# Query, key and value from operands split in two parts, packed in two halves; a negative identity; a bf16 bias

**Profiler page.** How to read it: one execution, slowest core, us unless ns; L and a number is a source line. 1 busy time by engine, 2 the same in 40 slices (tenths; PEclk the granted TensorE clock), 3 DMA queues, 4 the chain that set the end, 5 groups by cost and what they waited for, 6 DMA issues and landing times. The chain is left out here.

```text
span 1293.5 us, 22968 instructions
## 1 busy us (share of the span) xinstructions
PE 1194.3 (92%) x7336; PEld 1075.4 (83%) x7336; DVE 921.2 (71%) x1346; ACT 529.3 (41%) x1614; POOL 872.8 (67%) x849
## 2 busy tenths in 40 slices
PE   5879999999999999999999987159999999999996
PEld 4668888888888888888888876159999999999995
DVE  2699999999999999999999995134444444444441
ACT  0434445444544454444544442123433343334331
POOL 1166789889898998988889898524444445444542
PEclk9989999999999999999999998669999999999998
DMA  9584020220211202112020000448777777777770
GB/s 293 213 142 165 1 96 24 92 99 14 99 47 68 99 13 99 59 56 99 14 101 14 13 16 14 159 160 264 228 258 250 262 241 256 251 256 245 253 255 11
DMA packets 71998, 171.36 MB, mean 132 GB/s; under 512 B 23727, under 2 KB 45468, under 8 KB 67314
## 3 DMA queue, kind: packets, MB, share of 16 engines
q1 hardware_dynamic: 62034, 150.85, 35.9%
q0 software_dynamic: 9888, 19.54, 4.4%
HBM read 142.42 MB, written 31.68 MB: 135 GB/s over the span
## 5 line engine op out<-in xcount | busy, mean ns | idle before, releaser
L739 POOL TENSOR_TENSOR at_av_prod<-at_weight,at_qv 128x1536 f32<-128x1536 f32 x196 | 438.8, 2259 | 64.2 <-PE at_p_yT L481 63.0
L568 DVE TENSOR_TENSOR at_qk_prod<-at_qv,at_p_k 128x2304 f32<-128x2304 f32 x98 | 250.0, 2551 | 25.6 <-ACT at_qv L540 20.1
L604 DVE TENSOR_REDUCE at_score<-at_qk_prod 128x288 f32<-128x2304 f32 x98 | 249.3, 2544 | 0.1
L926 POOL DMA_INDIRECT out<-experts_y_out,experts_token x108 | 109.6, 1015 | 182.4 <-DVE experts_y_out L973 180.3
L992 ACT ACTIVATE experts_hT<-experts_p_he,w 128x384 f32<-128x384 f32 x216 | 125.7, 582 | 230.8 <-PE experts_p_he L1018 225.0
L426 PE MATMUL at_p_h<-WT,x_sb 128*128 128x196 f32 x1176 | 217.1, 335 | 2.9 <-ACT at_unread L521 2.2
L1031 PE MATMUL experts_p_oe<-w,experts_hT 128*128 128x192 f32 x1296 | 216.6, 326 | 0.0
L481 PE MATMUL at_p_yT<-ident,at_av_prod 128*128 128x128 f32 x1764 | 212.1, 275 | 3.4 <-POOL at_av_prod L739 3.4
L1031 PEld LDWEIGHTS experts_p_oe<-w,experts_hT 128*128 128x128 f32 x1296 | 209.8, 190 | 0.0
L481 PEld LDWEIGHTS at_p_yT<-ident,at_av_prod 128*128 128x128 f32 x1764 | 201.7, 142 | 6.0 <-POOL at_av_prod L739 3.8
L1018 PE MATMUL experts_p_he<-experts_xn_part,w_part 128*128 128x384 f32 x1080 | 200.3, 343 | 1.8 <-DVE experts_xn_part L961 1.8
(11 more groups left out here) (126 smaller groups left out, 1428.5 us busy)
## 6 DMA issues: line engine op xcount, KB each, us to landing
w_part<-w_part SPq DMA_DIRECT2D x36, 1536.0 KB, 6.6
x_sb<-xT SPq DMA_DIRECT2D x84, 448.0 KB, 6.2
w<-w_rows SPq DMA_DIRECT2D x36, 675.0 KB, 3.9
experts_x_in<-rows SPq DMA_DIRECT2D x36, 288.0 KB, 3.3
experts_x_in<-rows SPq DMA_DIRECT2D x36, 103.5 KB, 3.0
w_part<-at_w_high SPq DMA_DIRECT2D x4, 768.0 KB, 4.9
w_part<-w SPq DMA_DIRECT2D x4, 768.0 KB, 6.8
w_rows<-w SPq DMA_DIRECT2D x4, 576.0 KB, 13.8
```

The costliest lines, as they stand in the source:

```text
L568: nc.vector.tensor_tensor(qk_prod[:].rearrange("p (h k f) -> p h k f", h=HEADS, k=HEADS), q.broadcast_to([128, HEADS, HEADS, DV]), k.broad ...
L604: nc.vector.reduce_sum(score[t.parity][:, t.two * HEADS:(t.two + 1) * HEADS] .rearrange("p h k s -> p (h k s)"), qk_prod[:].rearrange("p ( ...
L739: last = nc.gpsimd.tensor_tensor(piece.rearrange("p (k h d) -> p k h d", k=HEADS, h=h1 - h0), w[:, :, h0:h1].broadcast_to(shape), v.unsque ...
L926: nc.gpsimd.indirect_dma_start(out, bass.IndirectOffsetOnAxis(ap=token[u][:, i:i + 1], axis=0), y_out[u][:, i, :], None, bounds_check=N - ...
```

**Timings so far.**

| quantity | value |
|---|---|
| median of 3 runs | 1294.1 us (1293.87 to 1294.1) |
| profiled execution, its time / its span | 1295.7 us / 1293.5 us |
| busy: PE / DVE / POOL / ACT | 92% / 71% / 67% / 41% of the span |
| granted TensorE clock, mean | 0.970 |
| largest group, GpSimd: `at_av_prod` | 438.8 us |
| VectorE: `at_qk_prod` / `at_score` | 250.0 / 249.3 us |
| TensorE: `at_p_h` / `at_p_yT` / `at_p_qv` | 217.1 / 212.1 / 148.7 us |

**Computes.**

```python
tokens = einsum('npd,hd->nph', patches, W) + b        # 12544 tokens, 768 -> 192
x = layernorm(tokens)
q, k, v = split(x @ W_attn.T, 3)                      # 192 -> 576; 12 heads, 2 x 8 features each
# for every token: attention of its 12 heads over its 12 heads, twice (o1, o2)
y = (o1 - lam_full * o2) * (1.0 - LAMBDA_INIT)
h = tokens + y @ W_out.T
expert = argmax(softmax(layernorm(h) @ gate_w + gate_b - gate_center))
h = h + (gelu(layernorm(h) @ w1[expert] + b1[expert]) @ w2[expert] + b2[expert])
```

**Patch.** Weights and normalized tokens are each split into an upper part and a rest, both of type `F32R`. Tokens are transposed into PSUM; ScalarE copies that out as the upper part; a matmul with a negative identity subtracts this copy in PSUM, and what is left is copied as the low part. The 192 features take two rows of 128 partitions, the second holding 64 features twice. Five products (`QKV_JOBS`) times two halves of 288 columns give query with half the keys, and value with the other half, in one pair of PSUM banks that all ten matmuls now need free. The bias is the sum of three bf16 rows of a 96-row matmul. The normalization is one step earlier, and TensorE's and ScalarE's orders in a step differ.

```diff
+QKV_PIECES = ((0, 0, QKV_HALF), (QKV_HALF, QKV_HALF + KD, D), (QKV_HALF + D, QKV_HALF, KD))
...
+QKV_JOBS = ((0, 0, 0), (1, 0, 0), (0, 0, 1), (0, 1, 2), (1, 1, 2))
...
-        LOADS = 16 * 17
+        LOADS = 16 * 16
...
-                sp.dma_start(c["bias"][:, 0:D], a["tok_b"].unsqueeze(0)).then_inc(loaded, 16)
-                sp.dma_start(c["WqkvT"][:], a["W_attnT"].rearrange("(k p) f -> p k f", k=ND)).then_inc(loaded, 16)
+                sp.dma_start(bias[:, 0:D], a["tok_b"].partition_broadcast(KD)).then_inc(loaded, 16)
+                for dst, src in ((c["Wqkv"][:, 0, :], a["W_attnT"][0:128, :]), (c["Wqkv"][0:KB, 1, :], a["W_attnT"][128:D, :]),
+                                 (c["Wqkv"][KB:128, 1, :], a["W_attnT"][128:D, :])):
+                    sp.dma_start(dst, src).then_inc(c["qkv_loaded"], 16)
...
+                nc.gpsimd.memset(c["bias"][:], 0.0).then_inc(bias_zero, 1)
+                nc.gpsimd.tensor_scalar(c["neg_ident"][:], c["ident"][:], -1.0, None, ALU.mult).then_inc(made, 1)
...
-                nc.vector.tensor_copy(c["bias"][:, D:DG], p_fold[0:1, at:at + E]).then_inc(made, 1)
+                nc.vector.tensor_copy(bias[:, D:DG], p_fold[0:KD, at:at + E]).then_inc(bias_step, 1)
+
+
+                dve.wait_ge(bias_zero, 1)
+                dve.wait_ge(bias_step, 1)
+                nc.vector.tensor_copy(c["bias"][0:1, :], bias[0:1, :]).then_inc(made, 1)
+                nc.vector.tensor_copy(piece[0][:], bias[:]).then_inc(bias_step, 1)
+                dve.wait_ge(bias_step, 2)
+                nc.vector.tensor_tensor(less[0][:], bias[:], piece[0][:], ALU.subtract).then_inc(bias_step, 1)
+                dve.wait_ge(bias_step, 3)
+                nc.vector.tensor_copy(c["bias"][32:33, :], less[0][32:33, :]).then_inc(made, 1)
+                nc.vector.tensor_copy(piece[1][:], less[0][:]).then_inc(bias_step, 1)
+                dve.wait_ge(bias_step, 4)
+                nc.vector.tensor_tensor(less[1][:], less[0][:], piece[1][:], ALU.subtract).then_inc(bias_step, 1)
+                dve.wait_ge(bias_step, 5)
+                nc.vector.tensor_copy(c["bias"][64:65, :], less[1][64:65, :]).then_inc(made, 1)
...
+    XN_AT = 2
...
-        xn = [sb(f"xn{i}", [128, D]) for i in range(2)]
+        xn = [sb(f"xn{i}", [128, D + KB]) for i in range(2)]
...
+        w_qkv_upper = qk_prod[:, 0:2 * 3 * D].rearrange("p (k f) -> p k f", k=2)
...
-        xT = sb("xT", [KD, ND, 128])
+        xT = sb("xT", [128, 3, 128], F32R)
+        w_qkv = [sb(f"w_qkv{part}", [128, 2, 3 * D], F32R) for part in range(2)]
...
-        p_xT = ps("p_xT", [KD, ND, 256])
-        p_qv = ps("p_qv", [128, 512])
-        p_k = ps("p_k", [128, 512])
+        p_xT = ps("p_xT", [128, 2, 256])
+        p_qkv = ps("p_qkv", [128, 2, 512])
...
@@ -417,6 +448,15 @@
             @block.tensor
             def _(pe):
                 def step(i, u):
+                    t = At(i, u, NORM_AT)
+                    if t.there:
+                        pe.wait_ge(xn_done, t.tile + 1)
+                        wait(pe, low_copied, 2 * t.tile)
+                        for k in range(2):
+                            mm = nc.tensor.matmul(p_xT[:, 0, k * 128:(k + 1) * 128], xn[t.two][:, k * 128:(k + 1) * 128],
+                                                  c["ident"][:], is_transpose=True, start=k == 0, stop=False,
+                                                  skip_group_check=True)
+                        mm.then_inc(xt_done, 1)
                     t = At(i, u, PATCH_AT)
                     if t.there:
                         if t.slot == 0:
@@ -429,11 +469,10 @@
                         mm.then_inc(patch_done, 1)
                     t = At(i, u, NORM_AT)
                     if t.there:
-                        pe.wait_ge(xn_done, t.tile + 1)
-                        wait(pe, xt_copied, t.tile)
-                        for k in range(ND):
-                            mm = nc.tensor.transpose(p_xT[:, k, 0:128], xn[t.two][:, k * KD:(k + 1) * KD], c["ident"][:])
-                        mm.then_inc(xt_done, 1)
+
+                        pe.wait_ge(xt_copied, t.tile + 1)
+                        nc.tensor.matmul(p_xT[:, 0, :].rearrange("p (x n) -> p x n", x=2), c["neg_ident"][:], xT[:, 0:3:2, :],
+                                         start=False, stop=True, skip_group_check=True).then_inc(less_xt_done, 1)
...
                         mm.then_inc(out_done, 1)
+                    t = At(i, u, SUM_AT)
...
+                        pe.wait_ge(av_done, t.tile + 1)
+                        wait(pe, yt_copied, t.tile)
+                        for k, pieces in ((0, HEADS), (1, HEADS // 2)):
+                            for n in range(pieces):
+                                at = (k * HEADS + n) * 128
+                                mm = nc.tensor.matmul(p_yT[:, k, 0:128], av_prod[t.two][:, at:at + 128],
+                                                      c["ident"][:], is_transpose=True,
+                                                      start=n == 0, stop=n == pieces - 1)
+                        mm.then_inc(yt_done, 1)
...
                     t = At(i, u, QKV_AT)
                     if t.there:
-                        pe.wait_ge(xt_copied, t.tile + 1)
+                        if t.tile == 0:
+                            pe.wait_ge(qkv_high, 1)
+                            pe.wait_ge(qkv_low, len(QKV_PIECES))
+                        pe.wait_ge(low_copied, 2 * (t.tile + 1))
                         wait(pe, qkv_copied, t.tile)
-                        for k in range(ND):
-                            nc.tensor.matmul(p_qv[:, 0:2 * D].rearrange("p (x f) -> p x f", x=2), xT[:, k, :],
-                                             c["WqkvT"][:, k, :].rearrange("p (x f) -> p x f", x=3)[:, 0:3:2, :],
-                                             start=k == 0, stop=k == ND - 1)
                         wait(pe, qk_done, t.tile)
-                        for k in range(ND):
-                            mm = nc.tensor.matmul(p_k[:, 0:D], xT[:, k, :], c["WqkvT"][:, k, D:2 * D],
-                                                  start=k == 0, stop=k == ND - 1)
+                        for n, (wp, k, xp) in enumerate(QKV_JOBS):
+                            for half in range(2):
+                                mm = nc.tensor.matmul(p_qkv[:, half, 0:QKV_HALF], xT[:, xp, :],
+                                                      w_qkv[wp][:, k, half * QKV_HALF:(half + 1) * QKV_HALF],
+                                                      start=n == 0, stop=n == len(QKV_JOBS) - 1)
                         mm.then_inc(qkv_done, 1)
-                    t = At(i, u, SUM_AT)
...
             @block.scalar
             def _(act):
+                act.wait_ge(qkv_masked, len(QKV_PIECES))
+                nc.scalar.copy(w_qkv[0][:], w_qkv_upper).then_inc(qkv_high, 1)
+
                 def step(i, u):
+                    t = At(i, u, NORM_AT)
+                    if t.there:
+                        act.wait_ge(xt_done, t.tile + 1)
+                        wait(act, qkv_done, t.tile)
+                        nc.scalar.copy(xT[:, 0:3:2, :], p_xT[:, 0, :].rearrange("p (x n) -> p x n", x=2)).then_inc(xt_copied, 1)
                     t = At(i, u, PROB_AT)
                     if t.there and not t.two:
                         act.wait_ge(less_done, t.pair + 1)
                         nc.scalar.activation(score[t.parity][:], score[t.parity][:], ACT.Exp, scale=SCALE)\
                             .then_inc(exp_done, 1)
+                    t = At(i, u, PATCH_AT)
+                    if t.there:
+                        act.wait_ge(patch_done, t.tile + 1)
+                        wait(act, h1_done, t.tile - STEPS + 1)
+                        wait(act, xn_done, t.tile - STEPS + 1)
+                        nc.scalar.copy(h0_sb[t.u][:], p_h[:, 0:DG]).then_inc(h0_done, 1)
                     t = At(i, u, NORM_AT)
                     if t.there:
-
-                        act.wait_ge(shift_done, t.pair + 1)
-                        wait(act, xt_done, t.tile - 1)
-                        nc.scalar.activation(xn[t.two][:], h0_sb[t.u][:, 0:D], ACT.Identity, bias=shift[:, t.one],
-                                             scale=rstd[:, t.one]).then_inc(xn_done, 1)
-                    t = At(i, u, NORM_AT)
-                    if t.there:
-                        act.wait_ge(xt_done, t.tile + 1)
-                        wait(act, qkv_done, t.tile)
-                        nc.scalar.copy(xT[:], p_xT[:, :, 0:128]).then_inc(xt_copied, 1)
+                        act.wait_ge(less_xt_done, t.tile + 1)
+                        nc.scalar.copy(xT[:, 1, :], p_xT[:, 0, 0:128]).then_inc(low_copied, 1)
+                        nc.scalar.copy(xT[KB:128, 2, :], p_xT[KB:128, 0, 128:256]).then_inc(low_copied, 1)
+                    t = At(i, u, PATCH_AT)
+                    if t.there:
```

(97 more changed lines are left out.)

**Predicted.** TensorE bounds the step at 7.50 us; the change cuts it to 6.58, so VectorE limits at 7.18. Some 92 steps save 0.32 us each, 29 us, less 1 to 2 us preparation: 1267 us, range 1257 to 1283.

**After the run.** Change in run time: +5.3%.

The changed kernel takes 1363.2 us (median of 4 runs, 1361.06 to 1364.91), against 1294.1 before: 1.0526 times the time, 95% interval 1.0505 to 1.0546. It is slower by 69 us, where 27 us less was forecast.

A forecast was written before the change was run, and what follows sets the result against it.

The forecast's parts named there:

- That TensorE bounded the kernel before: Attention phase, about 100 to 780 us: TensorE's seven groups follow each other without a gap, 7.50 us per 128-token step.
- The price of the new matmuls: On TensorE, each step: ten one-pass matmuls of 288 columns cost 1.38 us by width, 1.84 us at most.
- 6.58 was reckoned: TensorE's step after the change: 7.50 - 2.00 + 1.38 - 0.52 + 0.10 + 0.12 = 6.58 us, or 7.2 with the bounds.
- That VectorE would become the limit: Attention step: VectorE's arithmetic stays, about 7.09 us plus small handovers, so 7.18 us a step.
- The step that failed first: Shared key and query buffer: ten matmuls need 1.4 us and a copy, covered by over 4 us of other VectorE work.
- The second step that failed: Rank matmuls: with TensorE time to spare they come in time; VectorE's wait before was 0.25 us a step.
- The way in which it was said to come out slower: In-order ScalarE's copy chain stalls TensorE over 1 us each step; 7.68 us a step, about 1312 us; chance slower 0.07.
- One reading: Kernel before: VectorE's wait for the query copy, taken as 3.6 of 300 us.

**Why the prediction was wrong.**

The prediction was 1267 us, 27 us faster; the kernel took 1363.2 us against 1294.1, 69 us slower.

The main cause is the place of the sums over the values in TensorE's order, not the split operands. The change moved these 18 matmuls from behind query, key and value to ahead of them and of the ranks. That cost time in two ways:

- In every step it put 1.88 us into a ring of waits: product, residual add, projection (which needs the add of the tile before to have read its PSUM buffer), sums, ten matmuls, copy of query and value, next product. The ring measures 7.70 us, where VectorE needed 7.38 us a step in the mean once the ring was cut.
- In every seventh step it also put 1.88 us ahead of the ranks, for which VectorE waits. TensorE then stood idle, and in most cases the next sums ran at a low clock.

With the add alone moved ahead of the product on VectorE, and all else of the change kept, the kernel took 1269.8 us: projection, sums and ranks then no longer wait for the product, which removes both costs. With the ranks alone moved ahead of the sums, which leaves the ring, it took 1318.87. So of the 96 us between forecast and measurement the late ranks are 1363.2 - 1318.87 = 44 and the ring 1318.87 - 1269.8 = 49. With the old arithmetic and the sums moved early it took 1406.25 us: the order does this without any split operand.

Point by point:

- That TensorE bounded the kernel before, at 7.50 us a step: right for a step without ranks; the mean of all 97 was 7.65.
- The price of the new matmuls: nearly right. Ten were to take 1.38 us, at most 1.84; from 503.43 to 504.92 us they take 1.49. With the ring cut, TensorE is busy for 278.17 / 41 = 6.78 us of a step, where 6.58 was reckoned.
- That VectorE would become the limit at 7.18 us a step: right for the arithmetic. With the ring cut by the early add, VectorE is busy for 98% and the kernel takes 1269.8 us, 3 us from the forecast. That it comes so near is in part luck: the means over 97 steps are 7.65 us before and 7.38 with the ring cut, so the forecast's 7.50 and 7.18 were both too short, and the errors nearly cancel in the difference.
- The step that failed first: the ten matmuls wait for the product of the tile before, but "they need 1.4 us and a copy, and VectorE has over 4 us of other work meanwhile". It counted the ten matmuls from the product that frees their buffer. But TensorE reaches them only behind projection and sums, and the projection waits for the add that follows that same product. From the add's start at 500.31 us to the next product at 505.54 us this takes 0.50 + 0.74 + 1.88 + 1.60 + 0.51 = 5.23 us; VectorE's other work filled 4.40 us of that, and it stood empty for 0.83 us. The moved block was in the diff; the forecast gave the new order no price.
- The second step that failed: that the ranks would come in time, since TensorE has time to spare. The sums now stand ahead of them as well. VectorE's wait for them rose from 10.0 to 16.8 us of 300, and with the ranks alone moved ahead of the sums it fell to 3.6.
- The way in which it was said to come out slower, ScalarE's chain of transpose, copy, subtraction and low copies, was not what happened. The subtraction waited for nothing in 400 to 700 us, and the kernel with the early add, at 1269.8 us, has the whole chain.
- One reading was off without effect: the forecast took 3.6 of 300 us as VectorE's wait for the copy of query and value in the kernel before. The row has 3.6 us of idle time there and puts 1.3 of it down to that copy.

The Trainium skill, page "Perfetto Trace Analysis", section "Optimization Strategy", says that the same gap repeating on an engine that should be saturated can mean that there is not enough room in SBUF or PSUM for the next tile. The trace agrees: the projection waited for the add that frees its one PSUM buffer in 95 places, 126.9 us in all. The size of the gap does not give its price, though: with the add moved, the projection still waited for it in 59 places, 46.1 us in all from 70 to 760 us, and VectorE was busy for 98%. A second buffer was not tried.

The 44 us that went with the late ranks are about half VectorE's wait and half the low clock behind it. Step by step, the twelve steps with that wait were 23 us shorter with the ranks moved ahead, and the eleven slow ones behind them 20 us.

**What to carry to other kernels.**

When a change reorders the blocks of a software pipeline, write down each ring of waits, engine by engine, and add it up start to start. A step is as long as the longest of the busiest engine and the rings, and a block that is only moved, and so costs its own engine nothing, can lengthen a ring by all of its time. Do the same for steps that come seldom, here the seventh with its ranks: twelve such steps and the ones behind them held nearly half of the miss. In this profile the ring showed as busy shares that fell on both leading engines, TensorE from 98 to 84% and VectorE from 95 to 86%, with one gap that repeats each step. A good change can be hidden by the order of its blocks: the same matmuls and copies gave 1363.2 us and, with one add moved, 1269.8 us.

**What the runs showed of the hardware.**

A stall of TensorE was mostly paid twice. In the changed kernel VectorE waited 3.38 us for the ranks; then TensorE, whose projection needs VectorE's next residual add, stood idle for 3.57 us, and then its sums took 3.55 us, from 527.75 to 531.30, where they take 1.88 us in a step without ranks. The timeline and five stretches of the changed kernel (busy us of PE, granted clock, DMA share, GB/s), the last two from other such stalls:

```profile
527.01 0.90 PE L481 MATMUL at_p_o<-WoT,at_yT 128*128 128x196 f32 x4 [3.57 <-DVE at_rows L627]
527.75 3.80 PE L493 MATMUL at_p_yT<-ident,at_av_prod 128*128 128x128 f32 x18
531.30 1.56 PE L521 MATMUL at_p_qkv<-at_w_qkv,at_xT 128*128 128x288 f32 x10
```

```profile
523.40:527.00 3.60, 0.04 (x1) 1.00 0.72 230
527.00:531.60 4.60, 4.59 (x24) 0.63 1.01 394
531.60:540.00 8.40, 7.46 (x55) 1.00 0.11 40
...
352.20:356.80 4.60, 4.55 (x36) 1.00 1.02 399
...
760.46:764.49 4.03, 4.03 (x23) 0.65 0.00 0
```

The granted clock was 0.63 in the stretch from 527.00 us and 1.00 behind it; sums at about half their speed fit the lower of the two levels, 1.2 GHz, for most of it. The DMA queues were busy as well, but they do not explain it. Behind the stall that ended at 352.25 us the DMA share was 1.02 and the clock stayed at 1.00, with the sums at 1.88 us; behind the one that ended at 760.45 us the share was 0.00 and the clock 0.65.

The changed kernel has twelve such stalls behind late ranks, of 2.90 to 3.85 us, and the clock fell behind eleven of them. At 352.25 us TensorE had been idle for 2.90 us and kept its clock; at 468.35 us it had been idle for 2.90 us too, the clock was 0.66 and the sums took 3.05 us. No run shows what decides between the two. With the ranks alone moved ahead of the sums TensorE's longest wait for the add was 1.5 us, and the clock stayed at 1.00 through 400 to 700 us, where the changed kernel has 0.97.

The Trainium skill, page "TensorE: Matmul & The Clock Gate", section "Part 1: The HAM clock gate (the "warmup" mystery)", says that TensorE's clock is gated to half when the engine has been idle, and released by activity. The trace agrees in eleven of the twelve stalls; in the one shown above TensorE was idle for 3.57 us, then the clock was 0.63, then 1.00 again.
